# A decoder kernel of 50 blocks: one all-engine barrier behind each block in place of two

**Trace summary.** How to read it: one execution, slowest core, us unless ns; L and a number is a source line. 1 busy time by engine, 2 the same in 40 slices (tenths; PEclk the granted TensorE clock), 3 DMA queues, 4 the chain that set the end, 5 groups by cost and what they waited for, 6 DMA issues and landing times. The chain is left out here.

```text
span 1978.5 us, 40519 instructions; the slowest of 8 cores (1938.1 to 1978.5 us)
## 1 busy us (share of the span) xinstructions
PE 1631.0 (82%) x16050; PEld 1301.2 (66%) x16050; DVE 1234.0 (62%) x2581; ACT 1006.8 (51%) x1743; POOL 695.4 (35%) x610
## 2 busy tenths in 40 slices
PE   6999868998989989899999999999576456326686
PEld 2666536775879955699999999998455235313684
DVE  2555658654277755488878888788323399443383
ACT  2544315664768834477777777776232122111462
POOL 4183039881978844321222122211101012112210
PEclk9888879998989998799999999999877665555697
DMA  2000023311111100422221222120300300000400
GB/s 66 2 2 2 2 73 123 125 68 44 60 59 59 38 6 2 108 65 68 65 72 60 72 60 72 60 70 16 92 0 9 82 19 17 0 11 11 101 14 20
DMA packets 49173, 93.86 MB, mean 47 GB/s; under 512 B 12949, under 2 KB 31904, under 8 KB 48986
## 3 DMA queue, kind: packets, MB, share of 16 engines
q1 hardware_dynamic: 37202, 84.83, 13.8%
q10 hardware_dynamic: 11784, 6.45, 1.3%
HBM read 91.06 MB, written 0.20 MB: 46 GB/s over the span
## 5 line engine op out<-in xcount | busy, mean ns | idle before, releaser
L2404 ACT COPY x_sc<-ps 125x448 f32<-125x448 f32 x432 | 228.9, 533 | 146.0 <-PE ps L2266 121.2
L2298 PE MATMUL ps<-x_tok,x_sc 125*64 125x97 f32 x5184 | 261.1, 250 | 18.2 <-ACT x_sc L2409 17.9
L2472 DVE TENSOR_TENSOR x_sc<-x_sc,ps 125x896 f32<-125x896 f32 x216 | 218.8, 1082 | 70.3 <-PE ps L2279 70.3
L2298 PEld LDWEIGHTS ps<-x_tok,x_sc 125*64 125x64 f32 x5184 | 235.7, 138 | 25.8 <-issue 23.8
L2371 POOL TENSOR_TENSOR x_diag<-ident,x_negmax 112x448 fp32r<-112x448 f32 x36 | 33.6, 932 | 486.1 <-DVE x_negmax L2464 486.1
L2409 ACT ACTIVATE x_sc<-x_sc 125x896 f32<-125x896 f32 x216 | 190.3, 949 | 20.7 <-DVE x_sc L2472 20.5
L2264 PE MATMUL ps<-x_q_high,x_k_high 96*125 96x448 f32 x432 | 165.6, 383 | 2.9 <-DVE x_q_low L2447 2.5
L1698 POOL TENSOR_TENSOR f_h_low<-f_h,f_h_high 128x448 fp32r<-128x448 f32 x128 | 154.0, 1224 | 38.2 <-ACT f_h_high L1734 36.5
L2455 DVE TENSOR_TENSOR x_top<-x_top,x_sc 125x896 f32<-125x896 f32 x144 | 157.3, 1092 | 15.2 <-ACT x_sc L2404 0.4
L2266 PE MATMUL ps<-x_q_high,x_k_low 96*125 96x448 f32 x432 | 158.7, 367 | 0.0
L2265 PE MATMUL ps<-x_q_low,x_k_high 96*125 96x448 f32 x432 | 158.6, 367 | 0.0
(11 more groups left out here) (555 smaller groups left out, 3816.5 us busy)
## 6 DMA issues: line engine op xcount, KB each, us to landing
x_tok<-in_ctx SPq DMA_DIRECT2D x36, 568.4 KB
x_kT<-in_ctxT SPq DMA_DIRECT2D x36, 562.5 KB
x_raw<-in_ctx SPq DMA_DIRECT2D x32, 568.4 KB
f_gates<-gate_rows SPq DMA_DIRECT2D x8, 896.0 KB
f_w<-in_L_ffn_ew SPq DMA_DIRECT2D x12, 256.0 KB
f_raw<-in_L_ffn_WfcT SPq DMA_DIRECT2D x10, 256.0 KB
f_raw<-in_L_ffn_WprojT SPq DMA_DIRECT2D x10, 256.0 KB
x_top_tok<-in_ctx SPq DMA_DIRECT2D x4, 568.4 KB
```

Of the source, the lines that this page charges most:

```text
L2298: last = nc.tensor.matmul(mixed_of[side(j), k, 0:DC + 1], sc[:, n % 2, c, at:at + SIDE], tok[:, n % CONTEXTS, c, :], start=(c == 0 and k = ...
L2404: nc.scalar.copy(sc[:, n % 2, c, 0:R], g.ps[0:LP, c % RING, 0:R]).then_inc(s["copied"], 1)
L2472: nc.vector.tensor_tensor(part, part, under(g.ps[0:LP, SHIFTS, 0:R], CE), ALU.add).then_inc(s["shifted"], 1)
```

**Timings so far.**

- times of three runs: 1979.69, 2001.93, 2068.03 us
- median: 2001.93 us
- span of the profiled execution (slowest core): 1978.5 us
- spans of the eight cores: 1938.1 to 1978.5 us
- PE busy: 1631.0 us (82%)
- DVE busy: 1234.0 us (62%)
- ACT busy: 1006.8 us (51%)
- POOL busy: 695.4 us (35%)

**Reference program.**

```python
x = x + _L0_attn_ref(_layernorm(x), ...)          # 16 heads
x = x + _L0_xattn_ref(_layernorm(x), ctx_768, ...)  # ctx_768: 32 x 1500 x 96
x = x + _L0_ffn_ref(_layernorm(x), ...)           # shared and routed experts, top 2 of 8
x = x + _L1_attn_ref(_layernorm(x), ...)
x = x + _L1_xattn_ref(_layernorm(x), ctx_768, ...)
x = x + _L1_ffn_ref(_layernorm(x), ...)           # experts with a capacity
x = x + _L2_attn_ref(_layernorm(x), ...)
x = x + _L2_xattn_ref(_layernorm(x), ctx_768, ...)  # top-32 attention, state space, FiLM, FFN
x = x + _L2_ffn_ref(_layernorm(x), ...)
x = x + _L3_attn_ref(_layernorm(x), ...)          # rotary
x = x + _L3_xattn_ref(_layernorm(x), ctx_768, ...)
x = x + _L3_ffn_ref(_layernorm(x), ...)           # low-rank experts
```

**Modification.** The semaphores that a block cleared are not free at once. `clear` has GpSimd clear them, frees them, and allocates the same numbers again under the name `rest_...`, so that nothing else gets them. The next `stage` releases these numbers behind its own block's barrier, and then clears its own. The second barrier is gone, in `stage` and behind the `early` semaphores.

```diff
+RESTING = []
+
+
+def clear(nc, sems):
+
+    nc.clear_and_free_semaphores(sems)
+    RESTING.extend([nc.alloc_semaphore(f"rest_{sem.num}", num=sem.num) for sem in sems])
+
+
 @contextmanager
 def stage(nc, name, *signals):
 
     sems = {s: nc.alloc_semaphore(f"{name}_{s}") for s in signals}
     with nc.Block(no_gpsimd_drain=True) as block:
         yield block, sems
-    nc.clear_and_free_semaphores(list(sems.values()))
-    nc.all_engine_barrier()
+
+    for sem in RESTING:
+        nc.release_semaphore(sem)
+    RESTING.clear()
+    clear(nc, list(sems.values()))
...
         cross_attend(nc, g, sb, name, H, kT, tok, early, lambda h: wqk[:, h, :], lambda h: wvo[:, h, :])
-        nc.clear_and_free_semaphores(early)
-        nc.all_engine_barrier()
+        clear(nc, early)
...
     normed_attend(nc, g, sb, raw, early, wqk, q_col, wvo, bo)
-    nc.clear_and_free_semaphores(early)
-    nc.all_engine_barrier()
+    clear(nc, early)
...
         g = Tokens(B)
+        RESTING.clear()
```

**Outcome.** Change in run time: -1.4%.

The changed kernel takes 1952.21 us (median of 24 runs, lowest 1928.82), the kernel before 1979.98 us in the same comparison (24 runs; the 2001.93 us ahead of the change was the median of three). The ratio is 0.9861, 95% interval 0.9836 to 0.9886: 27 us less, between 23 and 32.

What follows compares the result with a forecast made beforehand. The seams, where all engines stand still, were taken to bound the kernel there. 53 x 0.37 us is 20 us, giving 1959 us from span 1978.5 or 1982 us from median 2001.93; predicted between them, 1971 us, range 1952 to 1999.

Steps and rivals of the forecast that it cites:

- whatever leaves a seam leaves the end time: Seams between blocks: all five engines stand still there, so any time removed from a seam comes off the end time.
- The number of barriers, 53: Second barrier passed 50 times at the seams, plus three extra behind the cross attentions; 53 seams in the sum.
- The price of 0.37 us for each barrier with the clear ahead of it: Each seam: 0.4 us as read, a little less for clears before GpSimd's own first work; 53 give 20 us, 1.0%.
- the clear is a small part of it, 44 ns of 0.4 us: Seam before the second modulation: GpSimd's clear takes 44 ns of the 0.4 us between TensorE passing the two barriers.
- GpSimd's clear lies beside the others' work, and that GpSimd seldom starts a chain: After each seam: GpSimd's drain and clear, some 0.15 us, run beside the next block's first work; GpSimd seldom starts the chain.
- loads move along, waits for them with them, and nothing is added on the other engines: Block heads: loads issue earlier by the removed stretch, transfer waits move with them, and other engines get nothing extra.
- The way to the other side, a lower granted clock with less idle time at the seams: TensorE's clock: slowest core granted 0.02 less loses 40 us, ending near 2015 us; slower by over 2% had chance 0.03.
- The predicted 1971 us: Whole kernel: a point between 1959 us (from the profiled span) and 1982 us (from the median of three); range 1952 to 1999.

**Why the prediction was right, and what it mis-sized.**

The main cause of the measured outcome is the second barrier itself, with the clear that every engine waited for ahead of it. Every engine stood in it at all 50 seams (the places where one block ends and the next begins), and three times more behind the cross attentions; in the trace of before, TensorE's sequencer needs 24.3 us in sum to get from its release by the blocks' own barriers to its release by the second ones. Taking them away made the time 0.9861 of what it was (0.9836 to 0.9886), 27 us less. Put back alone, with the later return of the semaphore numbers kept, it took the gain away: ratio 0.9997 (0.9951 to 1.0044).

- **That whatever leaves a seam leaves the end time: right.** No engine works there, so nothing could hide it. The mean span of the cores moved with the time that the traces show between the first and the last barrier, summed over the seams: by +1.1 us where the barrier was put back behind the clear (the sum +1.4), by -4.1 us where it was put back ahead of it (the sum, with first instructions that come later, -4.6), and by +58 us with five barriers in place of two (+51).
- **The number of barriers, 53: right.** The profile lists 11 instructions for one; 53 x 11 less the 18 of additional clears are the 565 instructions that went.
- **The price of 0.37 us for each barrier with the clear ahead of it: mis-sized.** This term was too small. Measured, it is 24.3 / 53 = 0.46 us. The starts of source lines have one decimal, 1740.4 and 1740.8 us at one seam, and I took a little off for clears. The median stretch is 0.45 us, and a few seams are dearer: behind the first attention it was 0.91 us, as the clear of its many semaphores alone took 197 ns. One seam with the smallest clear stood for all of them. 53 x 0.46 us is 24 us in place of 20.
- **That the clear is a small part of it, 44 ns of 0.4 us: right for that seam, low for the sum.** With the barrier put back ahead of the clear it takes 0.33 us, 17.6 us for 53 of them; the clears and their drains made up the other 6.7 us of the 24.3.
- **That GpSimd's clear lies beside the others' work, and that GpSimd seldom starts a chain: right at the size it has.** One clear moves GpSimd's first instruction from 0.01 to 0.23 us after the release; four blocks whose chain goes through GpSimd early grew by 0.2 to 0.33 us, about 0.9 us in all, and three blocks that GpSimd starts begin 0.6 us later in sum. It isn't free: with four clears in place of one, 7 us of the gain went beyond the 2 us of later first instructions, in part through these blocks.
- **That loads move along, waits for them with them, and nothing is added on the other engines: not wholly.** The normalization ahead of the rotary attention, which ends when its weights have landed, took 5.41 us before and 6.58 and 6.48 us in the two profiles of the changed kernel. The second load that SyncE and ScalarE issue there began as early as before, but took 0.95 to 1.49 us to issue on every core, where it took 0.43 and 0.46 us before. This is ScalarE's on core 4, before and after:

```profile
1770.30 0.46 ACTq L236 DMA_DIRECT2D a_wqk<-in_L_attn_wqr_swapped  x1
```

```profile
1751.31 1.35 ACTq L248 DMA_DIRECT2D a_wqk<-in_L_attn_wqr_swapped  x1
```

Two further blocks in which GpSimd does nothing grew by 0.37 and 0.40 us on every core; in the one, the weight block of the second sublayer, VectorE's first instruction came 0.46 us after the release in place of 0.11 us. All three delays are there in every profile without a second barrier (the changed kernel twice, and with four clears), and in none with it, not even where it stands ahead of the clear and GpSimd clears beside the next block's work. So GpSimd's clear alone doesn't make them; what does was not tried. Together they gave back up to 1.8 us.
- **The way to the other side, a lower granted clock with less idle time at the seams, a loss of 40 us against the 20 won: it did not happen.** The time named for it, near 2015 us, is 4 us above its own terms (1971 + 40). The clock of 0.862 against 0.883 came mostly from one block on one pair of cores (26 of the 40 us between cores 1 and 2 lay in the first attention), not from the seams. With five barriers at a seam the longest main loop, that of the fifth sublayer, kept its length (595.4 us on the core read, 592.7 before) and its granted clock of 0.99, near the upper of the two levels, 2.4 GHz.
- **The predicted 1971 us: high by 19 us, 0.2 us inside the lower end of the range (1952).** That the time still fell inside is luck. 20 us were taken off a point between the lowest and the median of three runs; over 24 runs the kernel before has 1979.98 us, so the start of the sum, 1991 us, was 11 us too high, and 8 us are the gain that was sized too small (28 us between the medians, not 20).

By the Trainium skill, page "Runtime: NRT & Kernel Launch", section "The ~15µs preamble/postamble breakdown", the pass of a semaphore through five engines in the launch's own barrier takes some 355 ns. The barriers inside this kernel, at 0.33 us without a clear, are near that size; they run otherwise, as GpSimd waits for the other engines' signals and then releases them, so the agreement shows no common cause.

Open: the 3 us between the 24.3 us of the seams and the 27 us of the first comparison lie within its interval, and no run here tells them from scatter; of the 58 us that five barriers at a seam cost 7 us are not accounted for, and with each clear done four times some 3 us. Why VectorE's first instruction and two loads come late where the second barrier is gone is open too.

**What to carry to other kernels.**

Where all engines meet, count the meetings and read the price of one from the sequencers' events at several of them, the dearest too, not from one at a tenth of a microsecond. A barrier that nobody is late for still costs each engine a third of a microsecond here, and anything one engine does between two barriers is paid by all; put it behind the last of them and defer what it protects (here the reuse of ids) to the next meeting. Here the barriers' own time came back within the interval of the measurement, since no other work can cover it; it was 1.2% of the kernel. Then look at the heads of the blocks, GpSimd's above all: there a few tenths of a microsecond were given back.

**What was not expected of the hardware.**

- A barrier's price does not shrink when several follow each other: 0.33 us in the median for one ahead of the clear, and 1.32 us for a row of four, though every engine is there already.
- Clearing one range of semaphores took GpSimd 44 ns at the shortest and 199 ns at the longest, with a drain of 41 to 101 ns ahead of it; where the numbers returned one block later there were 61 clears in place of 52.
- Issuing the second load of one block took SyncE and ScalarE 0.43 and 0.46 us in all four programs with a second barrier behind each block, and 0.95 to 1.49 us in both programs without it; the cause is open.
